# Landmark stage of an attention kernel: softmax of the landmark matrices on ScalarE, and four moves in TensorE's order

**Profile.** One profiled execution on the slowest core, in us unless ns is written; L12 is line 12 of the kernel. 1 busy time (PEld: TensorE's weight loads), 2 busy tenths in 40 slices (PEclk: granted clock), 3 DMA queues, 4 the chain that ended last, 5 costly groups with the idle time before them and its releaser, 6 DMA issues.

```text
span 928.4 us, 21048 instructions
## 1 busy us (share of the span) xinstructions
PE 878.4 (95%) x6733; PEld 684.3 (74%) x6734; DVE 540.9 (58%) x1561; ACT 443.2 (48%) x1005; POOL 366.2 (39%) x457
## 2 busy tenths in 40 slices
PE   8999999999999999999999999789999999999993
PEld 6566767565767566777666676579999999999983
DVE  4677757787767688676778786545642222222221
ACT  3624376624368543358562437635444444444440
POOL 3340003161323152322232221345776666666764
PEclk9999999999999999999999999899999999999997
DMA  4100000300000300000132007296544443334330
GB/s 125 47 1 1 1 2 35 103 1 1 1 1 25 113 3 1 1 2 1 67 118 91 1 1 178 75 335 153 78 77 71 71 62 60 63 61 59 61 54 3
DMA packets 49771, 51.23 MB, mean 55 GB/s; under 512 B 12832, under 2 KB 42912, under 8 KB 49696
## 3 DMA queue, kind: packets, MB, share of 16 engines
q0 software_dynamic: 16768, 19.01, 12.9%
q1 hardware_dynamic: 30608, 31.11, 10.8%
q10 hardware_dynamic: 2320, 0.14, 0.2%
HBM read 33.13 MB, written 19.06 MB: 56 GB/s over the span
## 4 chain that ended last, share of the span: by engine, by line
PE 71%; DVE 12%; DMA 6%; issue 5%; POOL 3%; SPq 1%; ACT 1%; ACTq 0%; POOLq 0%; DVEq 0%
PE PS L729 12%; PE PS L1214 12%; PE PS L1225 11%; PE PS L1112 8%; PE PS L766 6%; DVE neg_max L1478 3%; PE PS L845 3%; PE PS L839 3%; PE PS L938 3%; DMA out_dram<-low,row_of 3%; PE PS L917 3%; PE PS L834 2%; PE PS L1037 1%; PE PS L922 1%; DMA low<-rows_scratch,token_of 1%
## 5 line engine op out<-in xcount | busy, mean ns | idle before, releaser
L1478 DVE TENSOR_REDUCE neg_max<-PS 128x1 f32<-128x1024 f32 (+1 forms) x96 | 117.4, 1222 | 70.5 <-PE PS L845 28.6
L1214 PE MATMUL PS<-low 128*128 128x128 f32 x1264 | 154.5, 276 | 0.0
L2112 DVE TENSOR_SCALAR low<-PS,slot_gate 128x256 f32<-128x256 f32 x79 | 38.2, 484 | 195.6 <-PE PS L1225 116.0
L1225 PE MATMUL PS<-arena,low 128*128 x632 | 149.4, 380 | 0.0
L1214 PEld LDWEIGHTS PS<-low 128*128 128x128 f32 x1264 | 148.1, 193 | 0.2
L729 PE MATMUL PS<-ident,arena 128*128 128x128 f32 x1008 | 133.7, 277 | 5.4 <-ACT arena L1342 3.6
L1342 ACT COPY arena<-PS 128x1024 f32<-128x1024 f32 x96 | 97.8, 1018 | 80.5 <-PE PS L729 80.3
L729 PEld LDWEIGHTS PS<-ident,arena 128*128 128x128 f32 x1008 | 116.3, 145 | 25.8 <-issue 17.1
L1225 PEld LDWEIGHTS PS<-arena,low 128*128 128x128 f32 x632 | 114.3, 191 | 12.1
L1416 ACT ACTIVATE low<-PS 128x512 f32<-128x512 f32 x79 | 47.2, 597 | 154.8 <-PE PS L1214 154.7
L1329 ACT ACTIVATE arena<-PS,neg_max 128x1024 f32<-128x1024 f32 x64 | 71.3, 1114 | 71.9 <-DVE neg_max L1478 71.8
(11 more groups left out here) (281 smaller groups left out, 1372.1 us busy)
## 6 DMA issues: line engine op xcount, KB each, us to landing
arena<-in_L_ffn_W_dram SPq DMA_DIRECT2D x32, 512.0 KB, 7.3
out_dram<-t SPq DMA_DIRECT2D x4, 1024.0 KB, 9.4
arena<-in_x_dram SPq DMA_DIRECT2D x3, 1024.0 KB, 6.4
rows_scratch<-arena SPq DMA_DIRECT2D x4, 512.0 KB, 3.4
rows_scratch<-arena SPq DMA_DIRECT2D x8, 256.0 KB, 2.5
low<-rows_scratch,token_of POOLq DMA_INDIRECT x79, 2.8
out_dram<-low,row_of POOLq DMA_INDIRECT x79, 3.8
arena<-in_x_dram SPq DMA_DIRECT2D x2, 512.0 KB, 4.8
```

The lines of the kernel that those rows point to most:

```text
L1214: mm = pe.matmul(PS[:, 2 + p, hc * P:(hc + 1) * P], w1_now[:, p, c * H + hc * P:c * H + (hc + 1) * P], xgT[:, p, c, :], start=c == 0, stop ...
L1225: mm = pe.matmul(PS[:, 6 + p, 0:D], hT[:, p, c, :], w2_sb[:, bass.ds(e * (HC * D) + c * D, D)], start=c == 0, stop=c == HC - 1)
L1478: dve.tensor_reduce(dst, src, AX.X, ALU.max, negate=True).then_inc(s_max, 1)
```

**Timings so far.**

- median of 3 runs: 925.91 us (924.79 to 927.41)
- profiled execution: 930.18 us, span 928.4 us
- TensorE matmul busy: 878.4 us, 95%
- VectorE busy: 540.9 us, 58%
- ScalarE busy: 443.2 us, 48%
- GpSimd busy: 366.2 us, 39%
- chain of waits that ended last: TensorE 71%, VectorE 12%, DMA 6%, issue 5%, GpSimd 3%

**Computes.**

```python
kernel_2 = jax.nn.softmax(jnp.einsum('bhmd,bhld->bhml', q_l, k_l), axis=-1)   # 8 heads, 128 x 128
kernel_3 = jax.nn.softmax(jnp.einsum('bhmd,bhnd->bhmn', q_l, k), axis=-1)     # 8 heads, 128 x 1024
n1   = max over columns of sum |A|;  ninf = max over rows of sum |A|
Ak   = swapaxes(A) / (n1 * ninf)
for _ in range(6):
    Ak = Ak @ (2.0 * I - A @ Ak)
pinv = Ak
attn = kernel_1 @ (pinv @ (kernel_3 @ v))
```

**Modification.** The exponentials of the landmark matrices are taken from PSUM by ScalarE, one matrix at a time, with the negated maximum as bias and the row sums as a second result; VectorE's subtraction and row sums go. VectorE takes the next head's maxima between the two groups' normalizations. On TensorE, the first head's product with the values stands ahead of the norms (it stood in the next slot), the second query projection stands behind the spread of the scale, the `awake` ahead of the spread is left out, the seventh head's result is made one slot earlier, and the last piece of the inverse stands in the next stage's first slot.

```diff
@@ -261,7 +261,7 @@
         padded = sem("padded")
         pool_chain = Chain(sem("pool_chain"))
         dve_chain0 = Chain(sem("dve_chain0"))
-        dve_steps = Chain(sem("dve_steps"), 35)
+        dve_steps = Chain(sem("dve_steps"), 31)
         dve_chain2 = Chain(sem("dve_chain2"))
         x_loaded = sem("x_loaded")
         xb_ready = sem("xb_ready")
@@ -969,7 +969,7 @@
 
                     g, half = k % NG, k // NG
                     if k == 0:
-                        pe.wait_ge(pinv_in, i * NG + 2)
+                        pe.wait_ge(pinv_exp, i * NG + 1)
                     elif k == 2:
                         pe.wait_ge(pinv_ev, (i + 1) * n_pieces)
                     else:
@@ -1080,7 +1080,6 @@
                     k = piece_no[(p, g, pair)]
                     if p == "spread":
                         pe.wait_ge(pinv_ev, i * n_pieces + k - 2)
-                        awake(PIECE_BANK[k], 1)
                     if k >= n_pieces - 1 or p == "spread" or (p, g) == ("start", 0):
                         pe.wait_ge(pinv_ev, i * n_pieces + k - 1)
                     elif k <= POWERS + 1:
@@ -1091,6 +1090,7 @@
                         pe.wait_ge(q_ready, i * 4 + 2)
                     bank = PS[:, PIECE_BANK[k], :]
                     if p == "transpose":
+                        pe.wait_ge(pinv_exp, i * NG + 2)
                         mm = transposes(pe, PIECE_BANK[k], [RX[:, g, h, 1, :] for h in range(GH)])
                     elif p in ("norm 1", "norm inf"):
 
@@ -1119,7 +1119,7 @@
 
                 for s in range(NT + 1):
                     mine = slot_pieces.get(s, [])
-                    if s >= 2:
+                    if 2 <= s < NT:
                         finish(NT + s - 2)
                     for k in range(2):
                         if s < NT:
@@ -1130,22 +1130,24 @@
                         if s < NT:
 
                             scores(NT + s + 1, k)
-                    if s == 1:
-                        bulk_done(15)
-                    if 1 <= s <= NT:
+                    if 2 <= s <= NT:
                         values(NT + s - 1)
                     if s == NT - 1:
                         for k in range(2):
                             scores(2 * NT + 1, k)
-                    if s == NT:
-                        inverse_piece(*pieces[-1])
+                        finish(NT + s - 1)
+                        mine = mine[0:1]
                     if s == 0:
                         queries(0)
-                    for piece in mine[0:2] if s < NT - 1 else mine[0:1]:
+                    ahead_of = {0: 2, 1: 1}.get(s, 0)
+                    for piece in mine[:ahead_of]:
                         inverse_piece(*piece)
+                    if s == 0:
+                        bulk_done(15)
+                        values(NT)
                     if s == 1:
                         queries(1)
-                    for piece in mine[2:]:
+                    for piece in mine[ahead_of:]:
                         inverse_piece(*piece)
 
                 def head_values(hs):
@@ -1161,6 +1163,8 @@
                     if s < NT:
                         for k in range(2):
                             turn_probs(2 * NT + s, k)
+                    if s == 0:
+                        inverse_piece(*pieces[-1])
                     if s == 2:
                         pe.wait_ge(q_ready, i * 4 + 4)
                     for k in range(2):
@@ -1371,7 +1375,11 @@
                 exponentials(NT)
                 for g in range(NG):
                     act.wait_ge(pinv_in, i * NG + g + 1)
-                    act.activation(RX[:, g, :, 1, :], RX[:, g, :, 1, :], ACT.Exp).then_inc(pinv_exp, 1)
+                    for h in range(GH):
+                        ins = act.activation(RX[:, g, h, 1, :], PS[:, PIECE_BANK[g + 1], h * M:(h + 1) * M], ACT.Exp,
+                                             bias=small[:, 16 + 4 * g + h:17 + 4 * g + h],
+                                             accum_out=small[:, 56 + 4 * g + h:57 + 4 * g + h])
+                    ins.then_inc(pinv_exp, 1)
                 bulk(15, v[:, 6:8, :].rearrange("p t d -> p (t d)"))
                 for s in range(NT):
                     turned(NT + s)
@@ -1843,14 +1851,14 @@
                 for g in range(NG):
                     bank = heads(PS[:, PIECE_BANK[g + 1], :])
                     dve.wait_ge(pinv_mm, i * n_pieces + g + 1)
-                    link(dve.tensor_reduce(small[:, 16 + 4 * g:20 + 4 * g], bank, AX.X, ALU.max, negate=True))
-                    dve.tensor_tensor(RX[:, g, :, 1, :], bank, spread(small[:, 16 + 4 * g:20 + 4 * g]), ALU.add).then_inc(pinv_in, 1)
+                    dve.tensor_reduce(small[:, 16 + 4 * g:20 + 4 * g], bank, AX.X, ALU.max, negate=True).then_inc(pinv_in, 1)
 
                 for g in range(NG):
                     dve.wait_ge(pinv_exp, i * NG + g + 1)
-                    link(dve.tensor_reduce(small[:, 56 + 4 * g:60 + 4 * g], RX[:, g, :, 1, :], AX.X, ALU.add))
-                    link(dve.reciprocal(small[:, 24:28], small[:, 56 + 4 * g:60 + 4 * g]))
-                    dve.tensor_tensor(RX[:, g, :, 1, :], RX[:, g, :, 1, :], spread(small[:, 24:28]), ALU.mult).then_inc(pinv_ev, 1)
+                    link(dve.reciprocal(small[:, 24 + 4 * g:28 + 4 * g], small[:, 56 + 4 * g:60 + 4 * g]))
+                    dve.tensor_tensor(RX[:, g, :, 1, :], RX[:, g, :, 1, :], spread(small[:, 24 + 4 * g:28 + 4 * g]), ALU.mult).then_inc(pinv_ev, 1)
+                    if g == 0:
+                        maxima(NT + 1)
 
                 def inverse_piece(p, g, pair):
                     k = piece_no[(p, g, pair)]
@@ -1916,19 +1924,24 @@
                         dve.memset(small[:, 44 + u:45 + u], 0.0).then_inc(y_copied, 1)
                     picked_by(sure)
 
+                def head_rows_out(h):
+
+                    link(dve.reciprocal(row_inv[:, h:h + 1], row_sum[:, h:h + 1]))
+                    dve.wait_ge(pr_mm, i * UNITS + NT + h + 1)
+                    dve.tensor_scalar(W_sb[:, h, :], PS[:, 0, 256:256 + HD], row_inv[:, h:h + 1], None, ALU.mult).then_inc(pr_used, 1)
+
                 for s in range(NT + 2):
-                    if s >= 2:
-                        h = s - 2
-                        link(dve.reciprocal(row_inv[:, h:h + 1], row_sum[:, h:h + 1]))
-                        dve.wait_ge(pr_mm, i * UNITS + NT + h + 1)
-                        dve.tensor_scalar(W_sb[:, h, :], PS[:, 0, 256:256 + HD], row_inv[:, h:h + 1], None, ALU.mult).then_inc(pr_used, 1)
+                    if s >= 2 and s != NT:
+                        head_rows_out(s - 2)
                     mine = slot_pieces.get(s, [])
-                    if s < NT:
+                    if 1 <= s < NT:
                         maxima(NT + s + 1)
-                    if 1 <= s <= NT:
+                    if 1 <= s < NT:
                         out_t(NT + s - 1)
                     if s == NT - 1:
+                        head_rows_out(NT - 2)
                         maxima(2 * NT + 1)
+                        out_t(2 * NT - 1)
                         mine = mine[0:1]
                     if s == NT:
                         inverse_piece(*pieces[-1])

```

**Estimate beforehand.** TensorE was taken to bound the heads' stage, its idle time to be winnable: 0.6, 0.64, 0.66 and 0.5 us make 2.4 us a pass, 9.6 in four, less 1 (given as 8.5): 917.4 us, range 913.5 to 922.5.

**Outcome.** The kernel now needs 1.0% less time.

The changed kernel takes 916.74 us (915.16 to 917.86) beside 925.96 us of the kernel before: 9.2 us less, a ratio of 0.9895 with a 95% interval of 0.9883 to 0.9907. Measured again with the last two experiments, it is 921.72 us beside 928.58 us, a ratio of 0.9914 (0.9880 to 0.9947).

What follows compares the result with a forecast made beforehand.

Steps and rivals of the forecast that it cites:

- The path: Stage of the heads: TensorE sets the pace; its idle time, waits of 1.06, 0.64 and 1.14 us, can be won.
- The sum: Gains in the stage of the heads: 2.4 us a pass, 9.6 us in four passes, 8.5 us after taking 1 off.
- The softmax move itself wins little: ScalarE's two exponentials become eight, 2.8 us in all; second group normalized at about the same time as before.
- the earlier maxima: VectorE: the next head's maxima are already taken when the second group is normalized; no size given.
- The order's terms: TensorE's new order carries the gain: values 0.6 us, query projection 0.64 us, identity transposes 0.66 us a pass.
- the values in the gap: First head's values, a 0.64 us product, go into TensorE's 1.06 us gap before the norm products: about 0.6 us won.
- the projection over the wait: Query projection covers TensorE's wait for the spread scale before the first start products: 0.64 us won.
- the identity transposes: Transposes of the identity that nothing reads, before TensorE's wait for the spread scale, go: 0.66 us won.
- The end: Stage's end: values no longer wait 1.14 us, but the last head's result waits for its copy; half counted, 0.5 us.
- The deduction: Last pass: the chain of waits goes through an 11.15 us scattered write that needn't move with TensorE; 1 us off.
- The feared way to slower: ScalarE copies first head's turned probabilities late, values hold up the inverse 1.5 us a pass: about 932 us; slower, chance 0.04.

Runs made afterwards that it cites:

- the last two experiments: Changed kernel, unchanged, and kernel before, both run again on another chip than the first four experiments: 921.72 us, ratio 0.9914; one execution of the kernel before, 928.44 us.

**Why the prediction was right in the time, and where its terms were not.**

**The path.** The prediction said that TensorE sets the pace in the stage of the heads and that its idle time is what can be won. That is the main cause of the result: in the first pass TensorE's waits of 1.06, 0.64 and 1.14 us became one of 0.41 us, the place of 0.66 us of transposes that nothing read was filled with work, and the stage became 2.98 us shorter (61.23 to 58.25 us). In the last pass the chain of waits, which had run through VectorE's maxima, subtractions, sums and copies, runs through TensorE alone from the landmark scores to the first power.

**The sum.** It said 2.4 us a pass, and 8.5 us in all after a deduction of 1 us (9.6 less 1 is 8.6; the slip matters little): 917.4 us. Measured are 2.98 us in a pass without losses, and 916.74 us. Putting back one part of the change at a time splits the 2.98 us into three parts that add up:

| part of the changed kernel undone | stage, first pass | worth |
|---|---|---|
| softmax back on VectorE, order kept | 58.97 us | 0.72 us |
| values and projection at their old places | 59.96 us | 1.71 us |
| stage's end as before | 58.79 us | 0.54 us |

The program times agree with this roughly. The changed kernel, measured again, has a ratio of 0.9914 to the kernel before; the three kernels of the table have 0.9968, 0.9986 and 0.9945, so about 5, 7 and 3 us more, where four passes of these parts are 2.9, 6.8 and 2.2 us. The interval of the 0.9914 alone is 3 us wide to either side.

**"The softmax move itself wins little" failed.** It is worth 0.72 us a pass, a quarter of the gain; with the softmax alone put into the kernel before, the stage is 60.51 us, again 0.72 us shorter. The prediction compared when the second group is normalized (about the same time, and so it was: VectorE's second multiplication started 6.37 us after the landmark scores, before 6.36). What counts is what VectorE does next. Before, it took the next head's maxima, 1.22 us, and only then copied the turned matrices that the norm products wait for:

```profile
71.57 0.69 DVE L1853 TENSOR_TENSOR arena<-arena,small 128x512 f32<-128x512 f32 x1
72.18 1.22 DVE L1478 TENSOR_REDUCE neg_max<-PS 128x1 f32<-128x1024 f32 x1
73.31 1.28 DVE L1861 COPY arena<-PS 128x512 f32<-128x512 f32 x2
```

Now it begins the maxima while ScalarE is still at the second group, and after the multiplication it waits only 0.31 us for TensorE's transposes and copies, 7.37 us after the landmark scores in place of 8.10:

```profile
70.58 1.22 DVE L1486 TENSOR_REDUCE neg_max<-PS 128x1 f32<-128x1024 f32 x1
...
71.92 0.69 DVE L1859 TENSOR_TENSOR arena<-arena,small 128x512 f32<-128x512 f32 x1
72.92 1.29 DVE L1869 COPY arena<-PS 128x512 f32<-128x512 f32 x2 [0.31 <-PE PS L729]
```

The prediction had named the earlier maxima and put no price on them. The eight exponentials, each with its read of the row sum, followed each other every 0.34 us and cost 2.7 us of an engine that had the time. The page "ScalarE: Activation LUTs" of the Trainium skill (What ACT_TABLE_LOAD costs) gives an activation with a bias per partition as 280 ns and 0.833 ns an element, with some 93 ns of overlap between neighbours: an estimate of 0.29 us each at 128 elements. The trace has a little more.

**The order's terms were mis-sized, and they don't add up one by one.** The prediction added 0.6 us for the values in the gap, 0.64 us for the projection over the wait and 0.66 us for the identity transposes. Together the three are worth 1.71 us, not 1.9, and the transposes alone were worth nothing in the old order. With values and projection at their old places and the transposes left out, the first power starts 19.75 us after the landmark scores, and with the transposes left in 19.75 us too: the wait behind them grows from 0.64 to 1.03 us. Before, the first head's values, the transposes, the spread and the wait were one stretch of 2.00 us (77.30 to 79.30 us), and VectorE's maxima and scale set its end. In the changed kernel the spread and the projection fill a stretch of 2.05 us (76.92 to 78.97 us). What was won is the projection's old place behind the first start products:

```profile
80.30 1.88 PE L766 MATMUL PS<-arena,low 128*128 128x512 f32 x4
82.02 1.05 PE L1107 MATMUL PS<-arena 128*128 128x128 f32 x8
```

From its start to the next products that is 1.72 us. No run has the transposes in the new order. There VectorE's scale ends at 78.87 us and the start products begin at 78.97 us, so no wait is left that could hide them, and they would probably cost time.

**The end held.** Of the 1.14 us that TensorE waited at the stage's end for a head's result to leave PSUM (the seventh head's, which the prediction calls the sixth's), half was counted, 0.5 us; with the old end put back the stage is 0.54 us longer. As foreseen, the last head's own result now waits for its copy, 0.41 us.

**The deduction had the wrong place.** The prediction took 1 us off for the last pass, where a scattered write of 11.15 us might not move with TensorE. It moved in full: in all eight traces (both kernels, twice each, and four kernels with a part of the change) it begins 3.18 or 3.19 us after the stage's end, and that pass kept all of its 3.08 us. One loss that the traces show lies in the second pass, where the changed kernel's stage took 59.02 us in place of 58.25 in its first trace, and 63.78 us in its second, when the same kernel was run again. There VectorE stands with its operands ready, for 2.02 and 3.89 us, and TensorE then waits for it, 0.71 and 2.57 us; in the second trace its matmuls then run for some microseconds at about half speed. The first trace of the kernel before, which the prediction was made from, has no such pause. So the time came out right partly by luck, as two errors met: four passes of 2.98 us would have been 11.9 us, 2.3 more than the 9.6 counted, and 9.2 were measured. Of the 2.7 us between, the first trace of the changed kernel shows 0.8 in the second pass; where the rest lies in the median execution, no trace shows.

**The feared way to slower** was that ScalarE, longer busy with small exponentials, would copy the first head's probabilities too late for the values ahead of the norms. It didn't come: ScalarE began that copy of 1.07 us at 71.24 us, and TensorE came to the values at 73.26, about a microsecond after the copy's end.

**What stays open** is the pause of VectorE, and how often and how long it comes in either kernel. In seven of the eight traces VectorE stands in the same slot of the second pass. It stands for about 2 us in the changed kernel's first trace, in the kernel before's second, and with values and projection at their old places, which makes that pass 0.7 to 0.8 us longer. It stands for 3.45 to 5.10 us in the changed kernel's second trace and in three others (softmax back on VectorE, softmax alone in the kernel before, old end), and there the second pass exceeds the first by 4.95 to 6.72 us. It may be that the edits of VectorE's list make it longer: of the kernel before there are two traces, and neither has the long one. The softmax alone, with a stage 0.72 us shorter in three passes and 4.95 us of excess in the second, made the program slower by 0.25% (0.04 to 0.45); the excess would explain that if most of its executions had it, which one trace can't show. Nor do the traces tie the rest of the program to the change: from the stage's end in the last pass to the end of the program it is 356.6 to 360.7 us, in no order that follows the kernels.

**What to carry to other kernels.**

Where one engine sets the pace and idles in short waits, ask of each wait what useful, independent work could stand in it. As long as another engine sets the wait's end, taking filler out moves nothing, and the filler's time comes back as wait. A cheaper operation on another engine pays where it lets that engine reach the next thing that the pacing engine waits for, so follow the list past the changed operation. When parts of a program repeat, time the part from the trace, mark to mark: here that gave parts that add up to within 0.02 us, while program times wandered by several microseconds.

**What the runs showed of the hardware.**

In these traces an engine pauses with its operands ready. In the second pass VectorE stood for 3.89 us in the changed kernel's second trace and for 3.45 us with the softmax alone in the kernel before, 4.86 us with the softmax back on VectorE and 5.10 us with the old end, each time between 241 and 250 us. With the softmax back on VectorE, the only transfer from 243 to 250 us beside the scattered cells is one packet of 0.02 MB on a queue of instructions. But the first trace of the kernel before, which has no pause, has such a packet between 240 and 252 us too, so the packet alone explains nothing. The page "Advanced Engine Details and Errata" of the Trainium skill (ISA Cache) describes an instruction cache of two lines of 16 KB, 256 instructions each. A line that came late would be one explanation; no run here shows for which engine the packet was, and the cause stays open.

The clock of TensorE fell to 1.2 GHz after waits. The windows of the kernel before in the last pass, in its first trace (us, busy us of PE, PEld, DVE, ACT and POOL with counts, granted clock, DMA share, GB/s):

```profile
580.00:585.00 5.00, 1.41 (x21) 1.00 (x20) 1.31 (x2) 4.41 (x21) 2.13 (x5) 0.83 0.86 260
585.00:591.00 6.00, 6.00 (x39) 4.33 (x37) 2.55 (x7) 1.01 (x1) 0.71 (x3) 0.58 0.03 6
```

and of the changed kernel, after a scattered write of 9.06 us in place of 11.15:

```profile
570.00:575.00 5.00, 3.64 (x29) 2.76 (x33) 2.93 (x9) 4.50 (x18) 2.60 (x7) 1.00 0.30 100
575.00:580.00 5.00, 4.56 (x55) 3.26 (x51) 3.72 (x11) 3.80 (x17) 1.31 (x4) 1.00 0.01 2
```

TensorE had been busy 1.41 us of the 5 us in which the clock fell; the six microseconds after it ran at 0.58, the first five of them at 0.50, which is 1.2 GHz. In the changed kernel TensorE was busy 3.64 us of 5 at that place, and the clock stayed at full speed, 2.4 GHz. From the stage's end to the experts' first block, a stretch that holds this wait, the kernel before took 45.5 us here and 40.0 us in its second trace, where the clock stayed at 1.00 from 570 to 601 us. That may be why the profiled execution, 930.18 us, lies 4.2 us over the median, and then the 12.3 us between the two spans overstate the change. It isn't shown, as the two executions of the kernel before are only 1.7 us apart as a whole.
